# Layer norm of the next token group moved into the gate/up steps, with its bf16 rows kept in DRAM

### Which function is being tuned?

```python
xn = _layernorm(x)                       # x: (2, 16384, 1024) f32, no gain or bias
q1, q2, k1, k2, v = xn @ Wq1, ...        # 16 heads of q, 2 groups of k and v, D = 64; rope on q and k
sc = einsum('bhnqd,bhnkd->bhnqk', qw, kw) * scale      # windows of 256, stride 128
p = softmax(sc)
a = attn(q1, k1, v) - lam * attn(q2, k2, v)            # first L rows of the unrolled windows
s = a @ Wout + bout
h = silu(xn @ w_gate.T) * (xn @ w_up.T)                # HIDDEN = 3072, weights int * 1/127
g = silu(h @ w_down.T)
out = x + s * g
```

### Which lines change?

Chunks of the next group are loaded at steps 4, 9, ..., 39 of a group instead of 45, 47, ..., 59, and normalised four steps after the load instead of two; the two halves of the statistics are put into two steps. SyncE stores each normalised chunk as bf16 rows in DRAM (`scr_xn`), and in down steps 48 to 55 transposes one chunk each from there into `xn_fm`. The issue of the attention's DMA transposes stands ahead of the loads of a step, and the units transposed on TensorE are 44 instead of 48.

```diff
@@ -60,7 +60,7 @@
 NA = 3
 NG = 6
 NX = 4
-NPT = 48
+NPT = 44
 
 
 UNITS = []
@@ -129,7 +129,9 @@
 OUT_AT = {s: j for j, s in enumerate(OUT_STEP)}
 assert len(VALUE_AT) == NU // 4 and max(OUT_STEP) < NST
 
-LN_AT = {SPG * g + 45 + 2 * c: 8 * g + c for g in range(NGRP - 1) for c in range(8)}
+
+LN_AT = {SPG * g + 4 + 5 * c: 8 * g + c for g in range(NGRP - 1) for c in range(8)}
+XN_AT = {SPG * g + NM + c: 8 * g + c for g in range(NGRP - 1) for c in range(8)}
 
 TURN_AT = by_step(combine_step, NPT)
 
@@ -187,6 +189,7 @@
 
     scr_gu = ap("scr_gu", [24 * 128, 2048], BF16, "Internal")
     scr_wd = ap("scr_wd", [8 * 128, HID], BF16, "Internal")
+    scr_xn = ap("scr_xn", [(NGRP - 1) * 8 * 128, E], BF16, "Internal")
     scr_q = ap("scr_q", [ACH, 2, 128, 1024], BF16, "Internal")
 
     with ExitStack() as ctx:
@@ -601,6 +604,7 @@
         s_rd = mksem("s_rd")
         s_bi = mksem("s_bi")
         s_xe = mksem("s_xe")
+        s_xs = mksem("s_xs")
         s_xv = mksem("s_xv")
         s_ga = mksem("s_ga")
         s_up = mksem("s_up")
@@ -721,8 +725,8 @@
                             signs(v)
                             scale(2 * v)
                             scale(2 * v + 1)
-                        if s - 1 in LN_AT:
-                            rsqrt(LN_AT[s - 1])
+                        if s - 3 in LN_AT:
+                            rsqrt(LN_AT[s - 3])
                         if s - 1 in OUT_AT:
                             add_x(OUT_AT[s - 1])
 
@@ -763,12 +767,16 @@
                         e.dma_start_transpose(out=dT_sb[qd % 2][:, c],
                                               in_=d_sb[c][:].rearrange("p h k -> p (h k)")).then_inc(s_dt[c], 16)
 
+                    def store_xn(c):
+                        e.wait_ge(s_xe, c + 1)
+                        e.dma_start(out=scr_xn[c * 128:(c + 1) * 128, :], in_=xn_tm[:]).then_inc(s_xs, 16)
+
                     def transpose_x(c):
-                        e.wait_ge(s_xe, c + 1)
+                        e.wait_ge(s_xs, 16 * 8 * (c // 8 + 1))
                         if c % 8 == 0:
                             e.wait_ge(s_up, NM * (c // 8 + 1))
                         e.dma_start_transpose(out=xn_fm[:, :, (c % 8) * 128:(c % 8 + 1) * 128],
-                                              in_=xn_tm[:]).then_inc(s_xv, 16)
+                                              in_=scr_xn[c * 128:(c + 1) * 128, :]).then_inc(s_xv, 16)
 
                     def store(j):
                         e.wait_ge(s_os, j + 1)
@@ -786,6 +794,9 @@
                                 e.wait_ge(s_kc[i], 16 * 8)
                             for j in range(NX):
                                 load_xw(j)
+                        for u in COMBINE_AT.get(s - 1, []):
+                            if u >= NPT:
+                                transpose_d(u)
                         for dd, b, free in LOAD_AT.get(s, []):
                             load_down(dd, b, free)
                         if s in Q_AT:
@@ -797,11 +808,10 @@
                             if c >= 1:
                                 e.wait_ge(s_xe, c)
                             e.dma_start(out=xc[:], in_=x_ffn[(c + 8) * 128:(c + 9) * 128, :]).then_inc(s_x, 16)
-                        for u in COMBINE_AT.get(s - 1, []):
-                            if u >= NPT:
-                                transpose_d(u)
-                        if s - 3 in LN_AT:
-                            transpose_x(LN_AT[s - 3])
+                        if s - 5 in LN_AT:
+                            store_xn(LN_AT[s - 5])
+                        if s in XN_AT:
+                            transpose_x(XN_AT[s])
                         if s - 2 in OUT_AT:
                             store(OUT_AT[s - 2])
                         if s - 3 in OUT_AT and OUT_AT[s - 3] + NX < NJ:
@@ -1018,15 +1028,11 @@
                             maxima(us[0])
                         if s - 1 in OUT_AT:
                             gate_out(OUT_AT[s - 1])
-                        if s - 2 in LN_AT:
-                            c = LN_AT[s - 2]
+                        if s - 4 in LN_AT:
+                            c = LN_AT[s - 4]
                             e.wait_ge(s_rd, c + 1)
                             e.scalar_tensor_tensor(abias2[:], mvb2[:, 0:1], -1.0, rstd2[:],
                                                    ALU.mult, ALU.mult).then_inc(s_bi, 1)
-                        if s - 1 in LN_AT:
-                            e.wait_ge(s_x, 16 * (LN_AT[s - 1] + 1))
-                            e.bn_stats(bnb2[:, 0:6], xc[:, 0:512])
-                            e.bn_stats(bnb2[:, 6:12], xc[:, 512:1024]).then_inc(s_st, 1)
                         for v in RECIP_AT.get(s, []):
                             recips(v)
                         if len(us) == 2:
@@ -1034,8 +1040,12 @@
                         else:
                             for u in COMBINE_AT.get(s, []):
                                 combine(u)
-                        if s - 1 in LN_AT:
-                            e.wait_ge(s_st, LN_AT[s - 1] + 1)
+                        if s - 2 in LN_AT:
+                            e.wait_ge(s_x, 16 * (LN_AT[s - 2] + 1))
+                            e.bn_stats(bnb2[:, 0:6], xc[:, 0:512])
+                        if s - 3 in LN_AT:
+                            e.bn_stats(bnb2[:, 6:12], xc[:, 512:1024]).then_inc(s_st, 1)
+                            e.wait_ge(s_st, LN_AT[s - 3] + 1)
                             e.bn_aggr(mvb2[:], bnb2[:]).then_inc(s_mv, 1)
                         if s < NST:
                             gate_in(s)
@@ -1079,7 +1089,7 @@
                     def normalise(c):
                         e.wait_ge(s_bi, c + 1)
                         if c >= 1:
-                            e.wait_ge(s_xv, 16 * c)
+                            e.wait_ge(s_xs, 16 * c)
                         e.activation(xn_tm[:], xc[:], AF.Identity,
                                      bias=abias2[:], scale=rstd2[:]).then_inc(s_xe, 1)
 
@@ -1097,8 +1107,8 @@
                             evict_a(VALUE_AT[s - 1])
                         if us:
                             exps(us[0], 0)
-                        if s - 2 in LN_AT:
-                            normalise(LN_AT[s - 2])
+                        if s - 4 in LN_AT:
+                            normalise(LN_AT[s - 4])
                         if len(us) == 2:
                             exps(us[0], 1)
                             exps(us[1], 0)
```

### What does the profiler show before the change?

How to read it: one execution, slowest core, us unless ns; L and a number is a source line. 1 busy time by engine, 2 the same in 40 slices (tenths; PEclk the granted TensorE clock), 3 DMA queues, 4 the chain that set the end, 5 groups by cost and what they waited for, 6 DMA issues and landing times.

```text
span 1507.2 us, 27786 instructions; the slowest of 8 cores (1488.9 to 1507.2 us)
## 1 busy us (share of the span) xinstructions
PE 1439.3 (95%) x7505; PEld 627.8 (42%) x7650; DVE 973.4 (65%) x1805; ACT 811.8 (54%) x2494; POOL 749.9 (50%) x688
## 2 busy tenths in 40 slices
PE   3999989999989899999999999999999999999998
PEld 1444454444433334444444444444444444444443
DVE  4767757777766657777765457777654577777221
ACT  1223227777766665666654456666544466666100
POOL 2766744555546565445444544544444554554211
PEclk9878889999999999999999999999999999999999
DMA  7778855887648776545557954453588664442533
GB/s 183 162 191 176 203 175 121 161 188 174 162 107 197 188 162 161 117 90 117 121 146 210 250 145 102 106 117 89 136 231 204 178 137 106 103 105 61 178 112 127
DMA packets 202970, 225.95 MB, mean 150 GB/s; under 512 B 146497, under 2 KB 146754, under 8 KB 202562
## 3 DMA queue, kind: packets, MB, share of 16 engines
q1 hardware_dynamic: 196306, 198.18, 49.8%
q0 software_dynamic: 6512, 25.99, 11.1%
HBM read 177.15 MB, written 44.56 MB: 147 GB/s over the span
## 4 chain that ended last, share of the span: by engine, by line
PE 69%; DVE 5%; issue 4%; ACT 3%; POOL 2%; DMA 1%; SPq 1%; DVEq 0%; POOLq 0%; ACTq 0%
PE ps_f L886 19%; PE ps_f L857 18%; PE ps_f L866 18%; PE ps_m L933 6%; PE ps_s L827 4%; DVE negm L964 3%; POOL p_sb L699 2%; PE ps_m L919 2%; ACT p_sb L1054 2%; DMA dT_sb<-d_sb 1%; ACT tnh L1091 1%; DVE u_sb L997 1%; PE ps_m L903 1%; SPq L763 0%; ACT xn_tm L1083 0%
## 5 line engine op out<-in xcount | busy, mean ns | idle before, releaser
L1054 ACT ACTIVATE p_sb<-ps_s,negm 128x256 bf16<-128x256 f32 x1024 | 475.3, 473 | 291.2 <-DVE negm L964 289.2
L699 POOL TENSOR_TENSOR p_sb<-p_sb,rl 128x1024 bf16<-128x1024 bf16 x256 | 479.0, 1892 | 19.3 <-POOL rl L693 1.3
L857 PE MATMUL ps_f<-xn_fm,wgut 128*128 128x512 bf16 x1471 | 355.9, 381 | 7.8 <-issue 4.5
L866 PE MATMUL ps_f<-xn_fm,wgut 128*128 128x512 bf16 x1517 | 362.4, 380 | 1.0
L964 DVE TENSOR_REDUCE negm<-ps_s 128x2 f32<-128x512 f32 x512 | 327.9, 682 | 37.5 <-PE ps_s L827 37.1
L886 PE MATMUL ps_f<-h_sb,wd_sb 128*128 128x512 bf16 x1504 | 343.4, 380 | 2.6 <-issue 1.1
L1091 ACT ACTIVATE tnh<-ps_f,zbias 128x512 f32<-128x512 f32 x256 | 175.3, 685 | 173.2 <-PE ps_f L886 172.0
L693 POOL TENSOR_TENSOR rl<-rz,lamc 128x8 f32<-128x8 f32 x128 | 26.5, 207 | 486.2 <-DVE rz L971 486.2
L997 DVE SCALAR_TENSOR_TENSOR u_sb<-tnh,ps_f 128x512 bf16<-128x512 f32 x192 | 132.0, 687 | 162.8 <-ACT tnh L1091 162.8
L866 PEld LDWEIGHTS ps_f<-xn_fm,wgut 128*128 128x128 bf16 x1536 | 150.6, 98 | 182.1 <-issue 1.6
L886 PEld LDWEIGHTS ps_f<-h_sb,wd_sb 128*128 128x128 bf16 x1536 | 145.2, 98 | 181.1 <-issue 16.1
(11 more groups left out here) (77 smaller groups left out, 890.4 us busy)
## 6 DMA issues: line engine op xcount, KB each, us to landing
wgut<-scr_gu SPq DMA_DIRECT2D x72, 512.0 KB, 3.7
wd_sb<-scr_wd SPq DMA_DIRECT2D x43, 768.0 KB, 5.8
xw<-x_res SPq DMA_DIRECT2D x64, 256.0 KB, 4.3
out<-xw SPq DMA_DIRECT2D x64, 256.0 KB, 3.2
wgut<-wgu_i POOLq DMA_DIRECT2D x24, 512.0 KB, 8.0
scr_gu<-wgut SPq DMA_DIRECT2D x24, 512.0 KB, 5.5
xc<-x_ffn SPq DMA_DIRECT2D x24, 512.0 KB, 3.8
xa_f<-x_attn SPq DMA_DIRECT2D x17, 512.0 KB, 8.3
```

The lines of the kernel that those rows point to most:

```text
L699: e.tensor_tensor(p4, p4, rl[:, (u // 2) % 4, i:i + 4].unsqueeze(2).to_broadcast([128, 4, 256]), ALU.mult).then_inc(s_sc, 1)
L857: ins = e.matmul(ps_f[gate_use(i) % 3][:], wgut[w % NWB][:, k, :], half_of(xn_fm[:, k, :], hf), start=(k == 0), stop=(k == 7))
L866: ins = e.matmul(ps_f[(gate_use(i) + 1) % 3][:], wgut[w % NWB][:, 8 + k, :], half_of(xn_fm[:, k, :], hf), start=(k == 0), stop=(k == 7))
L1054: ins = e.activation(p_sb[u % 4][:, h, p, :], ps_s[(2 * u + h) % 3][:, p, :], AF.Exp, bias=negm[:, u % 4, i:i + 1], scale=1.0, accum_out=z ...
```

### How fast was the old version?

| what | value |
|---|---|
| three timed runs, us | 1624.58 (median), 1495.98, 1697.74 |
| the profiled execution: its own time, span of the slowest core | 1508.73 us, 1507.2 us |
| spans of the eight cores | 1488.9 to 1507.2 us |
| busy share of the span: PE, DVE, ACT, POOL | 95%, 65%, 54%, 50% |
| chain that ended last, its largest shares | PE 69%, DVE 5%, issue 4%, ACT 3% |
| `xn_fm<-xn_tm` DMA transposes | 24, median 4.2 us from issue to landing |
| `dT_sb<-d_sb` DMA transposes | 208, median 3.7 us from issue to landing |
| `xc<-x_ffn` loads | 24 of 512 KB, median 3.8 us from issue to landing |

### Did it help?

Run time went up by 0.99%.

The changed kernel takes 1516.16 us (median of four runs, 1513.03 to 1619.29) beside 1562.17 us (four runs, 1495.98 to 1697.74) of the kernel before. The medians and upper ends hold runs in which one half of the chip had a lower clock; the ratio leaves these out. It is 1.0099, with a 95% interval of 1.0065 to 1.0134: the change made the kernel about 1% slower. The profiled execution took 1515.42 us.

A forecast was written before the change was run, and what follows sets the result against it. TensorE, busy 95% of the span, was taken as the bound. About 9 us back in the first group's down steps and a microsecond or so from fewer transposes, against 3 us lost, net about 7: 1493 us, between 1474 and 1640.

The forecast's parts named there:

- late tanh evictions: First group's gate/up steps, which receive eight normalisations: a cost of 3 us.
- the other two boundaries: Group boundaries after the first: taking normalisation out of the down steps there gives nothing, as TensorE is already busy.
- ScalarE's busy share: First group's gate/up steps: ScalarE already busy 159 of 206 us, rising to about 169 with the eight normalisations.
- the small term: Four units fewer transposed on TensorE: worth a microsecond or so.
- the large one: First group's down steps: normalisations taken out and difference transposes ahead of loads, about 9 of 12.9 us back.
- The earlier issue of the transposes: First group's down steps: difference transposes go ahead of SyncE's load waits, where VectorE lost 7.2 us; part of the 9 us.
- The stretch taken for those down steps: First group's down steps: TensorE read as busy 84.9 of 98 us, with 12.9 us of waits nearly all the idle time.
- The rival named: DRAM transposes hold up queues at three boundaries, over 10 us each, ending near 1530 us; slower by over 2%: 0.13.

### Why was the prediction wrong?

The main cause of the measured outcome: in the gate/up steps the normalise was put ahead of the tanh in ScalarE's program. The tanh is what lets TensorE's next PSUM bank go, and it lies in a loop of VectorE and ScalarE (maxima, exponentials, tanh and the products made from it, each waiting for the one before) that takes 4.00 us a step, as long as TensorE's own work (about 4.02 us). So the 1.31 or 2.35 us by which each of the eight chunks of 128 tokens delayed the loop were not made up, and groups two and three lost 12.7 and 12.8 us, of which TensorE shows 10.6 and 10.8 us as idle time. With the normalise alone moved behind the tanh, those stages fell from 215.1 to 203.8 and from 210.0 to 198.7 us (202.4 and 197.2 before the change), and the kernel took 1490.34 us against 1516.16 us, which turns a ratio of 1.0099 into 0.9905.

- **The time forecast (1493 us, a gain of about 7 us) was wrong in its sign.** The range, whose top of 1640 us was set by the spread of the earlier times, held the time, but says little for the reasoning. That the change stayed within 2%, to which a chance of 0.80 was given, was luck: by the medians of the cores a gain of 14.3 us stood against losses of about 28 us in the gate/up steps, and most of the losses were not in the sum.
- **The step that failed: the price of the normalisations at their new place.** The prediction put 3 us on late tanh evictions in the first group's gate/up steps and wrote that "the other two boundaries give nothing". The boundaries indeed cost next to nothing, but groups two and three get eight normalisations each in their gate/up steps too, and these were put at nothing without a reason. They cost 25.5 us. The first group's steps lost 1.6 us on the slowest cores and 2.9 by the medians, so the one price that was given was about right; TensorE's wait there is for the attention differences (3.3 us against 1.1 before), not for the tanh.
- **It looked at a share where it needed an order.** ScalarE's busy share was taken as the danger sign, 159 of 206 us in the first group's gate/up steps. By the full stages of the changed kernel ScalarE is busy 163.7 of 211.5 us there, and that stage lost least; in group two it is busy 137.5 of 215.1 us, and that stage lost 12.7 us. ScalarE had room there, but not at that point of the step. Before the change the bank was free 1.2 to 2.1 us before TensorE wanted it; one normalise of 1.24 us fits into that, but eight of them, every second with a wait for its bias, do not where no step between gives anything back. In the down steps of groups two and three, about 7.2 us each (115.6 / 16), the same work at the same place ahead of the tanh had cost nothing that shows: they took 115.6 and 115.5 us with it and 116.2 and 116.1 without.
- In the step of the second chunk of group three ScalarE idled 1.09 us for the bias with the tanh's input ready behind it. The Trainium skill (PSUM — Partial Sum Buffer, Engine vs sequencer instructions) calls ScalarE's queue strict FIFO, and the trace agrees.
- TensorE's gap kept repeating, as a wait for a bank or for the exponentials, and the order alone took nearly all of it away (22.6 of 25.5 us), with no bank added. The Trainium skill (Perfetto Trace Analysis, Optimization Strategy) says a gap that keeps repeating on the engine that should be saturated can mean too few SBUF or PSUM buffers; here the order was enough.
- **Right in the main: the first group's down steps.** The forecast gain was 9 us from taking the normalisation out, with the earlier transposes, and about 1 us from four units fewer on TensorE. By the medians of the eight cores the stage went from 138.4 to 124.1 us. With 48 units transposed on TensorE again it took 127.5 us, so the small term measured 3.4 us, three times its forecast, as a wait of 2.1 us for their eviction belongs to it, and the large one by difference 10.9. The earlier issue of the transposes, to which part was credited, gave nothing: with their order put back the stage took 124.1 us. The falls of TensorE's clock to 0.50, one to three on each core before and none after, were not in the sum.
- **A slip in reading the stages.** The stretch taken for those down steps, 98 us with 13 idle, was the greater part of a stage of 135.4 us with 14.3 idle. The idle time was nearly all inside, so the sum did not suffer.
- **The rival named, slow transposes out of DRAM, did not come about.** They land in 5.2 us (median) against 4.2 us from SBUF, and the down steps of groups two and three, into which they are put, are 0.6 us longer, with TensorE busy throughout.
- **Of the loss, the late `rstd` of GpSimd, from which the bias is made, is the smaller part.** With bias and normalise a step later, but still ahead of the tanh, the two stages gave back 4.3 and 4.5 us of 12.7 and 12.8. The first group's gate/up steps lost 4.5 us in return, as the next chunk's load then came late.
- **Read from the traces alone, not tried by a run:** the first group lost less because TensorE also transposes there. Its steps take TensorE 4.10 and, every fourth, 4.66 us, about 0.24 us more than the loop, so a delay shrinks between chunks: behind the second chunk the bank was free 0.20 us before TensorE wanted it, and 1.81 us three steps later (slowest core). The 1.4 and 1.5 us by which the two stages stay longer than before with the normalise moved go with VectorE's part in the same loop, steps of 4.18 us behind the statistics and 4.54 us behind the late bias.

### What carries over to other kernels?

Before work is moved into a tighter loop, look at what stands behind it on its engine: an engine with a third of its time free still stalled TensorE here, as a 1.2 us instruction sat in front of the one that frees a PSUM bank, and the loop through that instruction was already as long as TensorE's step. Put such filler after the bank-freeing instruction, where the engine would wait anyway, see that its own inputs are there a step earlier, and that its buffer comes free in time for the next load. Price moved work in every stage that receives it, from that stage's step time, from the length of the loop that it joins and from what the busiest engine waits for, not from the busy share.

### What was not expected of the hardware?

A DMA transpose of a 128x1024 bf16 chunk out of DRAM took little longer than out of SBUF: 5.2 against 4.2 us to landing (medians). Eight of them in eight down steps, beside the down weights, added no wait of TensorE.

The 7.5 us by which the eight cores differed in the first group's down steps before the change went with TensorE's granted clock, which fell to 0.50 one to three times there. Where one fall could be read by itself, with 48 units transposed on TensorE, it cost 1.6 us (129.0 and 129.1 us on two cores against 127.4 to 127.5 on the others).
